# First layer norm's row scaling moved from VectorE to ScalarE, and transposed rows evicted ahead of scores

## What was changed

The scaling of a row tile, (x - mean) * rstd, was one operation on VectorE (`ln2`). It becomes an activation on ScalarE, x * rstd + (-mean * rstd), with a scale and a bias per row; GpSimd computes the bias in a third small operation. The statistics of a tile now wait until the scaling of the tile two before has read its own. Apart from that, `settle` also takes `th` and `tl`, so that the transposes' evictions are placed ahead of the next pair of scores, and each tile's statistics get 8 columns of `mv` in place of 4.

```diff
--- before.py
+++ after.py
@@ -336,7 +336,7 @@
     def settle(self):
 
         while True:
-            due = [x for x in self.later if x[1][0] in ("ev", "lo", "st", "res")]
+            due = [x for x in self.later if x[1][0] in ("ev", "lo", "st", "res", "th", "tl")]
             if not due:
                 return
             self.later.remove(due[0])
@@ -470,7 +470,7 @@
         self.qsel = al("qsel", [128, 4])
         self.rhs4 = al("rhs4", [128, 4], BF16)
         self.bns = al("bns", [128, 12])
-        self.mv = al("mv", [128, 8])
+        self.mv = al("mv", [128, 16])
         self.pc = al("pc", [128, 2])
         self.stg = [al(f"stg{i}", [128, 1024]) for i in range(STG)]
         self.rowb = al("rowb", [128, 1024])
@@ -531,7 +531,7 @@
         self.s = {}
         for name in ("c_const", "a_ls", "v_ls", "t_bank", "v_bank", "a_ev", "t_s", "a_exp", 
                      "v_pl", "v_sum", "t_pv", "v_tl", "a_oc", "v_t32", "a_n4", "v_n5", "v_bd", "g_bd",
-                     "v_bdr", "c_xo", "g_xo", "v_ln", "g_ln", "v_x1", "a_th", "v_me", "g_me", "v_const",
+                     "v_bdr", "c_xo", "g_xo", "v_ln", "g_ln", "a_x1", "a_th", "v_me", "g_me", "v_const",
                      "c_bias", "t_h", "a_g", "v_hl", "t_u2", "a_q2", "v_q2", "t_y", "v_yr", "v_lny",
                      "g_lny", "v_y", "g_x1r"):
             self.sem(name)
@@ -690,7 +690,7 @@
                     e.wait_ge(s["v_bank"], self.gno["o", k - 1, 1])
                 e.dma_start(out=self.xo, in_=self.d_xo[128 * k:128 * k + 128, :]).then_inc(s["c_xo"], 16)
             elif kind == "x1s":
-                e.wait_ge(s["v_x1"], k + 1)
+                e.wait_ge(s["a_x1"], k + 1)
                 e.dma_start(out=self.x1s[128 * k:128 * k + 128, :],
                             in_=self.lnx[k % 2]).then_inc(s["c_x1"][k % 2], 16)
 
@@ -793,7 +793,7 @@
                 last.then_inc(s["t_bank"], 1)
             elif kind == "tr":
                 self.pe_give(e, k)
-                e.wait_ge(s["v_x1"], k[1] + 1)
+                e.wait_ge(s["a_x1"], k[1] + 1)
                 for c in range(4):
                     ch = 4 * k[2] + c
                     last = e.transpose(self.fbank(k)[:, 128 * c:128 * c + 128],
@@ -993,6 +993,11 @@
                     e.wait_ge(s["c_at"][k % 2], 16 * (k // 2))
                 e.activation(out=self.atst[k % 2][:, 0], in_=self.t32, func=AF.Identity,
                              bias=self.qkvb[:, 16 + p:17 + p], scale=1.0).then_inc(s["a_n4"], 1)
+            elif kind == "ln2":
+                e.wait_ge(s["g_ln"], k + 1)
+                x, m = self.lnx[k % 2], self.mv[:, 8 * (k % 2):8 * (k % 2) + 8]
+                e.activation(out=x, in_=x, func=AF.Identity, bias=m[:, 4:5],
+                             scale=m[:, 3:4]).then_inc(s["a_x1"], 1)
             elif kind == "th":
                 _, ti, half = k
                 e.wait_ge(s["t_bank"], self.tno[k])
@@ -1156,11 +1161,9 @@
                 self.dve_res(e, k)
             elif kind == "ln":
                 e.wait_ge(s["v_bank"], self.gno["o", k, 1])
+                if k >= 2:
+                    e.wait_ge(s["a_x1"], k - 1)
                 self.dve_stats(e, self.lnx[k % 2], k, "v_ln")
-            elif kind == "ln2":
-                e.wait_ge(s["g_ln"], k + 1)
-                x, m = self.lnx[k % 2], self.mv[:, 4 * (k % 2):4 * (k % 2) + 4]
-                e.tensor_scalar(x, x, m[:, 0:1], m[:, 3:4], ALU.subtract, ALU.mult).then_inc(s["v_x1"], 1)
             elif kind == "tl":
                 _, ti, half = k
                 e.wait_ge(s["a_th"], 2 * ti + half + 1)
@@ -1171,7 +1174,7 @@
 
     def dve_stats(self, e, x, k, name):
 
-        m = self.mv[:, 4 * (k % 2):4 * (k % 2) + 4]
+        m = self.mv[:, 8 * (k % 2):8 * (k % 2) + 8]
         e.bn_stats(self.bns[:, 0:6], x[:, 0:512])
         self.step(e, e.bn_stats(self.bns[:, 6:12], x[:, 512:1024]))
         e.bn_aggr(m[:, 0:2], self.bns).then_inc(self.s[name], 1)
@@ -1298,7 +1301,7 @@
         s = self.s
         if k >= 3 and k % 2 == 1:
             n = (base + k - 3) // 2
-            y, m = self.yt[n % 2], self.mv[:, 4 * (n % 2):4 * (n % 2) + 4]
+            y, m = self.yt[n % 2], self.mv[:, 8 * (n % 2):8 * (n % 2) + 8]
             e.wait_ge(s["g_lny"], n + 1)
             e.tensor_scalar(y, y, m[:, 0:1], m[:, 3:4], ALU.subtract, ALU.mult).then_inc(s["v_y"], 1)
         if k >= 8:
@@ -1316,7 +1319,7 @@
         if dk == 1:
             e.wait_ge(s["v_yr"], base + k + 1)
             if n == 0:
-                e.wait_ge(s["v_x1"], 16)
+                e.wait_ge(s["a_x1"], 16)
             self.dve_stats(e, y, n, "v_lny")
 
 
@@ -1347,12 +1350,19 @@
         self.pool_rstd(e, 15, "v_lny", "g_lny")
 
     def pool_rstd(self, e, k, have, done):
-        m = self.mv[:, 4 * (k % 2):4 * (k % 2) + 4]
+        m = self.mv[:, 8 * (k % 2):8 * (k % 2) + 8]
         e.wait_ge(self.s[have], k + 1)
         e.tensor_scalar(m[:, 2:3], m[:, 1:2], 1.0e-5, None, ALU.add).then_inc(self.s["g_me"], 1)
         self.gme += 1
         e.wait_ge(self.s["g_me"], self.gme)
-        e.tensor_tensor(m[:, 3:4], m[:, 2:3], self.pc[:, 1:2], ALU.pow).then_inc(self.s[done], 1)
+        rstd = e.tensor_tensor(m[:, 3:4], m[:, 2:3], self.pc[:, 1:2], ALU.pow)
+        if done != "g_ln":
+            rstd.then_inc(self.s[done], 1)
+            return
+        rstd.then_inc(self.s["g_me"], 1)
+        self.gme += 1
+        e.wait_ge(self.s["g_me"], self.gme)
+        e.tensor_scalar(m[:, 4:5], m[:, 0:1], m[:, 3:4], -1.0, ALU.mult, ALU.mult).then_inc(self.s[done], 1)
 
 
 def _stage_core(inputs, b, r):
```

## The program it belongs to

```python
def _layernorm(x, axis=-1, eps=1e-5):
    m = jnp.mean(x, axis=axis, keepdims=True)
    v = jnp.var(x, axis=axis, keepdims=True)
    return (x - m) / jnp.sqrt(v + eps)

# attention: data [4, 4096, 1024]
qkv = jnp.einsum('btc,oc->bto', data, qkv_w) + qkv_b
q, k, v = heads(...)                      # 16 heads of 64
att = softmax(where(causal, q k^T / 8, -inf))
out = jnp.einsum('btc,oc->bto', att v, out_w) + out_b
# feed-forward: U1 [1024, 256], V1 [256, 4096], U2 [4096, 256], V2 [256, 1024]
P = jnp.einsum('bsd,dr->bsr', x, U1)
H = gelu(jnp.einsum('bsr,rf->bsf', P, V1) + b1)
Q = jnp.einsum('bsf,fr->bsr', H, U2)
y = jnp.einsum('bsr,rd->bsd', Q, V2) + b2
# layer
x = _layernorm(x + attention(x))
x = _layernorm(x + ffn(x))
```

## The kernel as it stood

| | |
|---|---|
| time, median of 3 runs | 2525.92 us (2523.35 to 2620.24) |
| profiled execution, its own time | 2537.47 us |
| span of its slowest core (core 0); all cores | 2535.6 us; 2503.1 to 2535.6 us |
| TensorE matmul busy in the span | 2311.0 us (91%) |
| VectorE, ScalarE, GpSimd busy | 1576.6 us (62%), 986.0 us (39%), 122.9 us (5%) |
| chain that ended last, by engine | PE 77%, DMA 7%, issue 5%, DVE 5%, ACT 2%, POOL 2% |
| stretch 1655 to 2057 us (402 us): PE, DVE, ACT busy | 347.05, 305.38, 150.68 us |
| stretch 2057 to 2095 us (38 us): PE, DVE, ACT busy | 29.51, 21.19, 7.62 us |
| granted TensorE clock in these two stretches | 0.94, 0.93 |

### One profiled run, no edit

The page is one execution under the profiler, slowest core; times in us unless marked ns, Lnnn a source line. Parts: engine busy times, 40 slices in busy tenths (PEclk is TensorE's granted clock), DMA queues, the critical chain, the costliest instruction groups (busy, mean ns, idle before and its releaser), DMA issues.

```text
span 2535.6 us, 39708 instructions; the slowest of 8 cores (2503.1 to 2535.6 us)
## 1 busy us (share of the span) xinstructions
PE 2311.0 (91%) x14212; PEld 1001.0 (39%) x14440; DVE 1576.6 (62%) x1461; ACT 986.0 (39%) x1238; POOL 122.9 (5%) x108
## 2 busy tenths in 40 slices
PE   4799999999999999899999999599889779999996
PEld 1344444444434333444444444243333333434432
DVE  3226577688778888455666777588787462333343
ACT  3324354465545455333443444344334122222211
POOL 0000000000000000000000000011010110011021
PEclk8899999999999999999999999799999899999998
DMA  7755473364344230525324322443221350010021
GB/s 199 204 196 176 146 257 101 105 228 154 120 149 140 79 105 26 191 88 167 117 89 141 129 80 67 154 138 95 80 68 45 105 170 28 1 67 34 34 67 50
DMA packets 181983, 291.07 MB, mean 115 GB/s; under 512 B 42912, under 2 KB 121888, under 8 KB 178720
## 3 DMA queue, kind: packets, MB, share of 16 engines
q1 hardware_dynamic: 181792, 288.52, 35.1%
HBM read 196.21 MB, written 92.27 MB: 114 GB/s over the span
## 4 chain that ended last, share of the span: by engine, by line
PE 77%; DMA 7%; issue 5%; DVE 5%; ACT 2%; POOL 2%; SPq 1%; DVEq 0%; ACTq 0%; POOLq 0%
PE S L877 13%; PE F L760 9%; PE F L761 9%; PE F L759 8%; PE O L903 7%; PE O L910 7%; PE O L760 5%; PE O L761 5%; PE O L759 5%; PE S L761 3%; PE S L759 3%; PE S L760 3%; DMA arA<-x_scr 2%; DMA stg<-x_fullT 2%; DMA stg<-qkv_wT 2%
## 5 line engine op out<-in xcount | busy, mean ns | idle before, releaser
L1085 ACT ACTIVATE arB<-S,mneg 128x1024 f32<-128x1024 f32 (+6 forms) x640 | 583.2, 964 | 552.8 <-PE S L877 317.1
L760 PE MATMUL F<-arA 128*128 128x512 bf16 x1080 | 419.2, 388 | 53.5 <-issue 16.0
L877 PE MATMUL S<-arB 64*128 64x512 bf16 (+7 forms) x3840 | 414.2, 345 | 22.3 <-ACT arB L1085 10.5
L759 PE MATMUL F<-arA 128*128 128x512 bf16 x971 | 376.5, 388 | 51.0 <-DVE arA L1112 33.7
L761 PE MATMUL F<-arA 128*128 128x512 bf16 x1079 | 418.4, 388 | 0.4
L1203 DVE TENSOR_TENSOR wsum<-wsum,arB 128x2048 f32<-128x2048 f32 x144 | 329.1, 2286 | 7.1 <-ACT arB L1085 1.4
L1217 DVE TENSOR_TENSOR arB<-arB 128x2048 bf16<-128x2048 f32 x96 | 219.8, 2290 | 129.4 <-ACT arB L1085 126.3
L877 PEld LDWEIGHTS S<-arB 64*128 64x128 bf16 x3840 | 150.1, 95 | 301.2 <-issue 204.4
L903 PE MATMUL O<-arB 128*64 128x512 f32 (+4 forms) x1280 | 241.6, 499 | 0.0
L760 PE MATMUL O<-arA 128*128 128x512 bf16 x510 | 197.0, 386 | 31.6 <-DVE arA L1168 17.2
L1279 DVE TENSOR_TENSOR arA<-arA 128x512 bf16<-128x512 f32 x128 | 90.6, 710 | 216.5 <-ACT arA L1010 207.3
(11 more groups left out here) (114 smaller groups left out, 2233.8 us busy)
## 6 DMA issues: line engine op xcount, KB each, us to landing
arB<-ks_scr SPq DMA_DIRECT2D x80, 512.0 KB, 4.4
arB<-vs_scr SPq DMA_DIRECT2D x80, 512.0 KB, 5.5
xs_scr<-arA SPq DMA_DIRECT2D x12, 2048.0 KB, 11.5
arA<-xs_scr SPq DMA_DIRECT2D x12, 2048.0 KB, 9.3
stg<-x_fullT SPq DMA_DIRECT2D x32, 512.0 KB, 5.7
ks_scr<-arA SPq DMA_DIRECT2D x64, 256.0 KB, 2.6
vs_scr<-arA SPq DMA_DIRECT2D x64, 256.0 KB, 3.0
stg<-qkv_wT SPq DMA_DIRECT2D x24, 512.0 KB, 5.3
```

Source lines behind the costliest of these rows:

```text
L759: e.matmul(out, lh, rh, start=start, stop=False)
L760: e.matmul(out, lh, rl, start=False, stop=False)
L877: last = e.matmul(self.S[par][:, h, q0:512], kt[hp, a], qt[hp, b, q0:512], start=(a + b == 0), stop=(a == 1 and d < 0))
L1085: e.activation(out=self.p32[G % P_SLOTS][:, par, :, q0:512], in_=self.S[par][:, :, q0:512], func=AF.Exp, bias=self.mneg[:, u:u + 1], scale ...
```

## Expected

TensorE was taken to bound the kernel. Some 24 us of waits and about 6 us of half clock would go, some 6 us come back: net 24 us, giving 2502 us, range 2478 to 2529 us.

## Timing with the edit

Run time stayed within half a per cent, up by 0.33%.

The kernel after took 2532.0 us (median of 7 runs, 2529.56 to 2536.53) against 2525.26 us before (median of 7 runs): ratio 1.0033, 95% interval 1.0021 to 1.0045, so about 7 us slower. The forecast was 2502 us.

The account below looks back on a forecast made before the run.

Parts of the forecast that it names:

- Where the time could be won: Last attention stage: of TensorE's 29.1 us waiting on VectorE's evictions of transposed tiles' low parts, some 24 us go.
- The 3.8 us in which the transposes waited for the scaling: Last attention stage: transposes waiting for the scaling, 3.8 us, which were to stay despite the change.
- what comes back: Last attention stage: some 6 us return; ScalarE waits in order for late statistics, early evictions delay low parts.
- so the work fits: ScalarE, busy about a third of the stretch, can take 16 scalings of about 1.06 us.
- The half clock: TensorE after long waits: matmuls at half clock, 0.63 us against 0.38 us; about 6 us of this would go.
- The way to the other side: Twelve interleaved tiles: ScalarE's wait grows to about 4 us each, scores stall, 48 us outweigh 30 won: 2544 us.

## Afterwards

### Why the prediction was wrong

**The main cause of the outcome.** The change removed about 20 us of TensorE's waiting and made 25 us of new waiting. ScalarE takes its work in the order of the program. It now meets the scaling of a tile of 128 rows before the exponentials of the next pair of scores, and there it waits for its input: for statistics that VectorE makes late, behind sums of 2.3 us each, and for three small operations of GpSimd behind them. Until the exponentials have read the banks of the scores, TensorE cannot write the next ones: 24.9 us in six waits on the profiled core, where before there were none. Around the change, from the first residual addition to the last eviction of the low bfloat16 part of a transposed tile, the program became 3.2 us longer (454.4 to 457.6 us, mean of eight cores). With the scaling left on ScalarE and placed four steps later, the score waits are gone and the same stretch takes 426.2 us.

**Where the time could be won: right, the size somewhat too large.** The prediction said that TensorE's waits for VectorE's eviction of the low part of the transposed rows, 29.1 us, were what the change could take, and that some 24 us of them would go. They fell to 10.5 us, by 18.6 us. Of the two reasons that it gave, the scaling leaving VectorE's queue in front of that eviction did most: moving only the scaling cut all waits of this kind from 30.7 to 12.7 us, placing only the evictions earlier cut them to 21.1 us, and both together to 10.5 us. The two parts largely remove the same waits and must not be added. The 3.8 us in which the transposes waited for the scaling were said to stay; they became 4.7 us.

**The step that failed: what comes back.** The prediction let some 6 us come back, for ScalarE waiting in order for late statistics and for delayed low parts of the exponentials together, and argued that ScalarE was busy for only a third of the stretch, "so the work fits". The work did fit, but what ScalarE lacked was its input, not time. Its 16 scalings take 19.9 us and its waits for them 63.1 us, and 24.9 us of TensorE's waits on exponentials followed, about four times the 6 us. A busy share says nothing about an engine that stands still in front of one item while finished inputs for the next lie ready. The evidence was in the trace of before: VectorE waited 1.21 us for GpSimd's result because VectorE had just made the statistics itself. Another engine that does the scaling waits for VectorE's backlog too. In the longest case these were sums of 4.68 and 1.23 us, the statistics, and GpSimd's operations, 8.74 us for ScalarE in all. Over all tiles 27.4 us of the wait passed before the statistics were finished and 35.7 us behind them: the third GpSimd operation took 0.5 us on average, near the 0.6 us that the prediction counted, but the power operation before it went from 0.68 us to 1.28 us. The Trainium skill, page "Perfetto Trace Analysis", section "Tensor Engine Instruction (MATMUL, LD_WEIGHTS)", says that ScalarE, VectorE and GpSimd take their instructions strictly first in, first out. The trace agrees for ScalarE: scores of the next pair were being written from 1758.39 us, and their exponentials began at 1769.08 us, behind the scaling.

**The half clock: not won.** About 6 us were counted for matmuls that run at the lower level of the clock after a long wait. The waits moved instead, and the clock with them: the granted clock of the stretch on core 0 is 0.94 before and 0.94 after, and 0.96 with the scaling placed later. Six score matmuls of the same size took 0.66 us before and 1.15 us behind the new wait of 7.32 us. The size was sound: with the scaling placed later, TensorE computes for 386.5 us in the stretch on core 0 where it was 393.0 us before and 393.2 us after, and it stands idle for 39.2 us where it was 62.3 and 64.6 us. So about the 30 us of gain that the prediction counted could be had, 29.6 us on this core (455.3 to 425.7 us), once no score waits came back; of the waits on the low part 19.5 us went, and the rest is smaller waits and the clock.

**The way to the other side.** The prediction named it correctly, a growing wait of ScalarE that stalls the scores, in an average size of 4 us per tile. ScalarE's waits are indeed 63.1 us over 16, 3.9 us each, but TensorE had only six waits behind them, 24.9 us in all. So the outcome is between the forecast and this case, 2532 us where that case gave 2544 us. The backlog that feeds this case stood in the trace of before, and the prediction used it for no more than the 6 us.

**Rivals that fell.** That the earlier evictions made the score waits: alone they gave 2.9 us of such waits and a stretch 9.3 us shorter than before. That ScalarE's or GpSimd's added work made them: with all that work kept and only placed later there are none.

**A rival that is part of the cause.** That ScalarE waits for GpSimd's three small operations rather than for the statistics. It is not the whole: with the statistics one step earlier and those operations kept, ScalarE's wait fell from 63.1 to 52.5 us, TensorE's score waits from 24.9 to 20.7 us and the stretch by 4.2 us. But it is more than half of ScalarE's wait, 35.7 of 63.1 us. Of the waits that reached TensorE, the two of 7.32 us came mostly from late statistics (7.1 us each of ScalarE's 8.74 us), those of 4.21 and 4.02 us mostly from GpSimd (4.3 of 4.33 and 3.7 of 4.79 us).

**Was ScalarE worth anything?** With the evictions ahead and the scaling four steps later but on VectorE, the stretch is 425.4 us and the time 0.9894 of before (0.9879 to 0.9909); on ScalarE it is 426.2 us. With the evictions ahead, the gain lay in where the scaling stands in the list, not in the engine. The later place without the earlier evictions was not tried.

**What stays open.** The measured loss is 7 us and the stretch explains 3 us. The feed-forward part behind it, whose instructions the change leaves alone, was 438.2 us on the mean of eight cores before and 441.1 us after, and 437.9 to 441.4 us in the five other kernels; whether this is more than scatter is open. In the same two executions the part ahead of the stretch, also unchanged, went the other way, from 1624.0 to 1619.3 us. And the time of the slowest core moves by more than 7 us from one measurement to the next: the kernel before, measured again beside the experiments, had medians of 2542.3 and 2532.3 us. The mean span of its cores moved less, and over all executions compared it is 2516.8 us before and 2519.2 us after, 2.4 us more, near the 3.2 us of the stretch. So a small loss in place of the forecast gain is shown; that it is 7 us is not. How much a shorter GpSimd part alone would give back was not tried either.

### What to carry to other kernels

Before an operation is moved to an engine with spare time, ask when its inputs are ready, and what stands behind it in the new engine's order. If they are made late, by an engine with a backlog or by a chain of small operations, the wait, not the work, is the price, and it is paid by whoever needs the next item. Here placing the scaling four steps later, behind the exponentials that it had stood ahead of, was worth 31 us, and the change of engine nothing beside it. When two parts of a change cure the same wait, count it once.

### What the hardware showed beside this

A scaling of 128x1024 float32 on VectorE took 2.75 us next to GpSimd's addition of the same size and 0.81 us without it. In the kernel before, ten of the sixteen scalings took 2.75 to 2.80 us. Each of them began 0.09 to 0.14 us after such an addition, since GpSimd goes on to it right after it has made the scale that VectorE waits for; the other six, with no addition beside them, took 0.81 us. Placed later on VectorE, away from this moment, fifteen of the sixteen take 0.80 to 0.81 us:

```profile
L1163 DVE TENSOR_SCALAR arA<-arA,mv x16: 798/808/2756, 1665.5 to 2054.8; 128x1024 f32<-128x1024 f32 x16
```

So of the 32.5 us that the scaling seemed to cost before, about 19.5 us (32.5 - 16 x 0.81) were spent beside GpSimd's additions and not on the scaling itself. The Trainium skill, page "SBUF — State Buffer", section "SBUF: two separate sides", says that VectorE, in some of its modes or with two inputs from SBUF, and GpSimd lock a shared pair of ports against each other for a whole instruction. The trace agrees in the main: in the longest wait the 2.75 us scaling began 0.14 us after GpSimd's addition of 2.34 us and ended 0.55 us behind it. GpSimd suffers in turn: its power operation on 128x1 takes 0.57 us in a quiet place and 2.40 us beside a sum of VectorE, and averages 1275 ns in the kernel after, against 682 ns before. Before, VectorE had nothing to do but wait for this result in part of the tiles (17.4 us over the sixteen); after, it goes on computing meanwhile, which fits the rise but was not tested by itself:

```profile
L1358 POOL TENSOR_TENSOR mv<-mv,pc 128x1 f32<-128x1 f32 x16 | 20.4, 1275 | 2.4
...
L1365 POOL TENSOR_SCALAR mv<-mv 128x1 f32<-128x1 f32 x16 | 8.1, 504 | 2.8 <-POOL mv L1358 2.8
```
